# Folded bias rows summed by TensorE, two loads issued by ScalarE, and new instruction lists in a four-layer graph network

## The diff under test

The columns (layernorm gains, biases) and the first query weight are issued by ScalarE's DMA queue ahead of its first operation, where SyncE issued them fifth and seventh. For stream 0 of the first layer ScalarE writes the rounded transpose straight from PSUM, and the full-precision one after it. The low parts of the first key and query weight are made by VectorE instead of GpSimd. `bo0` and `bo3` are loaded as one row each onto one partition, and `fold` gets a third matmul that adds the row; VectorE then only copies the result. `b2` comes with the large load of rows. The model's durations are changed, filler matmuls behind 7 us of the model's time are counted by 260 ns instead of 430 ns and rounded up, and all five lists are new.

```diff
+EARLY = ("k0", "q0")
+DIRECT = {(0, "0")}
+BESIDE = {("load_cols", 0, 0, 0), ("w_load", JOB["q0"], 0, 0)}
...
-ROWS = (("bo0", "L0_gnn_bo"), ("b2", "L0_gnn_b2"), ("bo3", "L2_gnn_bo"), ("bo4", "L3_gnn_bo"),
+ROWS = (("bo0", "L0_gnn_bo"), ("bo3", "L2_gnn_bo"), ("b2", "L0_gnn_b2"), ("bo4", "L3_gnn_bo"),
...
+WARMED, FILLER_WARM = 7000, 260
...
     "SP":
-        "load.0.0.1 load.0.0 w_load.0.0 load.1.0 load_cols.0.0 w_load.2.0 w_load.1.0 load_adj.2.0 load_adj.0.0 load.2.0 w_load.3.0 w_load.4.1 "
-        "w_load.4.2 load_rows.0.0 load_adj.1.0 load.3.0 load_adj.3.0 w_load.4.3 w_load.4.0 w_load.5.2 w_load.5.3 w_load.5.1 load_rows.1.0 "
+        "load.0.0 load.0.0.1 w_load.1.0 load_cols.0.0 w_load.0.0 load.1.0 load_adj.0.0 load.2.0 w_load.2.0 load_rows.0.0 w_load.3.0 "
+        "w_load.4.0 load_adj.2.0 load.3.0 load_adj.1.0 w_load.4.2 w_load.4.3 w_load.4.1 load_rows.1.0 w_load.5.2 w_load.5.1 w_load.5.3 "
...
     "PE":
-        "T.0.0 k.0.0 T.1.0 k2.0.0 q.0.0 v.0.0 q2.0.0 v2.0.0 T.2.0 S.0.0 S.0.0.1 S.0.0.2 S.0.0.3 fold.0.0 v.1.0 k.1.0 q.2.0 k.2.0 k2.1.0 "
+        "T.0.0 q.0.0 k.0.0 k2.0.0 q2.0.0 T.1.0 S.0.0 S.0.0.1 S.0.0.2 S.0.0.3 T.2.0 fold.0.0 v.0.0 v2.0.0 k.1.0 q.1.0 k2.1.0 P.0.0 q2.1.0 "
...
     "DVE":
+        "stats.0.0 stats.0.0.1 apply.0.0 apply.0.0.1 w_lo_dve.1.0 w_lo_dve.0.0 stats.1.0 square.0.0 apply.1.0 stats.2.0 floor.0.0 bias.0.0 "
...
     "POOL":
-        "consts.0.0 rstd.0.0.1 rstd.0.0 w_lo_pool.0.0 rstd.1.0 T_rest.0.0 w_lo_pool.1.0 w_lo_pool.2.0 rstd.2.0 v_low.0.0 T_rest.2.0 "
+        "consts.0.0 rstd.0.0 rstd.0.0.1 T_rest.0.0 rstd.1.0 rstd.2.0 w_lo_pool.2.0 T_rest.1.0 w_lo_pool.3.0 rstd.3.0 v_low.0.0 add_row.0.0 "
+        "T_rest.2.0 add_row.2.0 norm.0.0 v_low.1.0 w_lo_pool.4.1 T_rest.3.0 w_lo_pool.4.2 rstd.0.mid w_lo_pool.4.3 add_row.0.mid "
...
+            if (s, l) in DIRECT:
+                hi = op("T_hi", s, l, 0, t, ("load_cols", 0, 0, 0))
+                return hi, op("T_rest", s, l, 0, op("T_full", s, l, 0, hi))
...
             count = (start[op] - max(free, since[n])) // FILLER if since else 0
+            if start[op] > WARMED and since:
+                count = -(-max(start[op] - max(free, since[n]), 0) // FILLER_WARM)
...
+                if op in BESIDE:
+                    continue
...
+                    if s == 0:
+                        sp.dma_start(own_rows[0:1, :, :], src.unsqueeze(0)).then_inc(rows_in[0].sem, 16)
+                    else:
+                        sp.dma_start(rows_all[:, FIRST_ROWS:len(ROWS), :], src.unsqueeze(0).broadcast_to([P, src.shape[0], D])).then_inc(rows_in[1].sem, 16)
...
                     for c in range(C):
-                        last = mm(flat(op, D), cols[f"bv{l}"][:, c:c + 1].broadcast_to([P, P]), staged(j, 0)[:, c, :], start=c == 0, stop=c == C - 1)
+                        mm(flat(op, D), cols[f"bv{l}"][:, c:c + 1].broadcast_to([P, P]), staged(j, 0)[:, c, :], start=c == 0, stop=False)
+
+                    last = mm(flat(op, D), ident[0:1, 0:1].broadcast_to([1, P]), own_rows[0:1, 1 if l else 0, :], start=False, stop=True)
...
+            act.dma_start(cols_all[:, :], t["columns"]).then_inc(cols_in.sem, 16)
+            j = JOB["q0"]
+            first = t[JOBS[j][1]].rearrange("(k p) n -> p k n", p=P)
+            act.dma_start(staged(j, 0), chunk(first, j, 0)).then_inc(w_in[slot_of[j, 0, 0]].sem, 16)
...
+                    if (s, l) in DIRECT:
+                        read(u)
+                        act.wait_ge(cols_in.sem, 16)
+                        for c in range(C):
+                            last = activation(xT[s][:, 0, c], halves(u)[:, c], ACT.Identity, bias=cols[SHIFT[l]][:, c:c + 1], scale=cols[GAIN[l]][:, c:c + 1])
+                        last.then_inc(hi_taken.sem, 1)
...
-                elif name == "fold_add":
+                elif name == "fold_out":
                     row = rows[f"bo{l}"]
                     filled_by(("fold", 0, l, 0))
-                    dve.wait_ge(rows_in[1 if l else 0].sem, 16)
-                    taken_by(("fold", 0, l, 0), V.tensor_tensor(row, flat(("fold", 0, l, 0), D), row, ALU.add))
+                    taken_by(("fold", 0, l, 0), V.tensor_copy(row, flat(("fold", 0, l, 0), D)))
```

More of the change, by code:

```diff
@@ L82 @@
            "store": (500, 2150)},
-    "PE": {"T": (436, 601), "k": (956, 1121), "q": (956, 1121), "v": (956, 1121), "S": (1050, 1200), "fold": (860, 1030), "P": (436, 601), "O": (298, 463),
+    "PE": {"T": (436, 601), "k": (956, 1121), "q": (956, 1121), "v": (956, 1121), "S": (1050, 1200), "fold": (1290, 1460), "P": (436, 601), "O": (298, 463),
            "o": (956, 1121), "h": (956, 1121), "y": (956, 1121), "qk": (956, 1121), "S1": (444, 609), "P1": (218, 383),
@@ L89 @@
     "DVE": {"square": (370, 450), "floor": (220, 310), "bias": (370, 450), "edges": (220, 310), "stats": (1080, 1110), "T_lo": (600, 680), "v_rest": (602, 680), "mask": (980, 1110), "P_lo": (598, 677), "O_out": (534, 612), "o_add": (790, 870),
-            "y_add": (609, 692), "mask1": (457, 595), "p_inv": (90, 150), "rescale": (400, 480), "apply": (420, 500), "fold_add": (340, 420), "centre": (400, 480), "w_lo": (600, 682)},
+            "y_add": (609, 692), "mask1": (457, 595), "p_inv": (90, 150), "rescale": (400, 480), "apply": (650, 730), "fold_out": (400, 480), "centre": (400, 480), "w_lo": (600, 682), "w_lo_dve": (600, 690)},
     "POOL": {"consts": (850, 980), "rstd": (720, 720), "affine": (2580, 2680), "add_row": (1240, 1300),
@@ L101 @@
            ("o_add", 0): (600, 680), ("o_add", 3): (600, 680), ("S1", 4): (888, 1053)}
-STEP_APART = {("load", 0): (500, 1900), ("stats", "0"): (600, 630), ("rstd", "0"): (680, 680), ("apply", "0"): (210, 290),
+STEP_APART = {("load", 0): (500, 1900), ("stats", "0"): (600, 630), ("rstd", "0"): (680, 680), ("apply", "0"): (325, 405),
               ("A", 4): (432, 597), ("o_add", 4): (395, 475), ("stats", 4): (600, 630), ("rstd", 4): (680, 680), ("store", 4): (500, 2050)}
-MOVED = {"load": 1350, "load_adj": 600, "load_cols": 200, "load_rows": 6500, "w_load": 900}
-MOVED_FIRST = {("load", 0): 1500, ("load_rows", 0): 1100, **{("w_load", JOB[name]): 1350 for name in ("k0", "q0", "v0", "o0", "w1")}}
+MOVED = {"load": 900, "load_adj": 450, "load_cols": 200, "load_rows": 6000, "w_load": 900}
+MOVED_FIRST = {("load", 0): 1000, ("load", 1): 1400, ("load", 2): 1400, ("load_rows", 0): 100, ("w_load", JOB["k0"]): 1500, ("w_load", JOB["q0"]): 1500, ("w_load", JOB["w1"]): 1300}
 START, COLD = 730, 12500
 HOP = {"SP": 100, "PE": 50, "ACT": 40, "DVE": 40, "POOL": 85}
-SHARED = {"apply": "DVE", "square": "DVE", "floor": "DVE", "bias": "DVE", "edges": "DVE", "rescale": "DVE", "centre": "DVE", "affine": "POOL", "add_row": "POOL", "v_low": "POOL",
+SHARED = {"w_lo_dve": "DVE", "apply": "DVE", "square": "DVE", "floor": "DVE", "bias": "DVE", "edges": "DVE", "rescale": "DVE", "centre": "DVE", "affine": "POOL", "add_row": "POOL", "v_low": "POOL",
           "norm": "POOL", "h_lo": "POOL", "w_lo_pool": "POOL", "T_rest": "POOL"}
@@ L122 @@
     "SP":
[4 rows of a table removed]
[4 rows of a table added]
     "PE":
[19 rows of a table removed]
-    "ACT":
[20 rows of a table removed]
-    "DVE":
[24 rows of a table removed]
-    "POOL":
[10 rows of a table removed]
[19 rows of a table added]
+    "ACT":
[20 rows of a table added]
+    "DVE":
[24 rows of a table added]
+    "POOL":
[10 rows of a table added]
 }
 TAKER = {"T": "T_lo", "k": "k_out", "q": "q_out", "v": "v_rest", "S": "exp", "P": "P_lo", "O": "O_out", "o": "o_add", "h": "gelu",
-         "qk": "qk_out", "S1": "exp1", "P1": "P1_out", "u": "u_out", "A": "o_add", "y": "y_add", "fold": "fold_add"}
+         "qk": "qk_out", "S1": "exp1", "P1": "P1_out", "u": "u_out", "A": "o_add", "y": "y_add", "fold": "fold_out"}
 def graphs(s, l):
@@ L231, in low_of @@
 def low_of(j):
-    return "w_lo" if isinstance(JOBS[j][1], tuple) else "w_lo_pool"
+    return "w_lo" if isinstance(JOBS[j][1], tuple) else "w_lo_dve" if JOBS[j][0] in EARLY else "w_lo_pool"
 def graph():
@@ L269, in graph @@
             l = FOLDED[name]
-            op("fold_add", 0, l, 0, op("fold", 0, l, 0, *loads, ("load_cols", 0, 0, 0)), ("load_rows", 1 if l else 0, 0, 0))
+            op("fold_out", 0, l, 0, op("fold", 0, l, 0, *loads, consts, ("load_cols", 0, 0, 0), ("load_rows", 0, 0, 0)))
     def halved(name, s, l, i, high, low, *deps):
@@ L341, in graph @@
         nx = normalised(s, "0", *load)
-        row = op("add_row", s, "0", 0, *nx, ("fold_add", 0, 0, 0))
+        row = op("add_row", s, "0", 0, *nx, ("fold_out", 0, 0, 0))
         o = attention(s, 0, split(s, "0", *nx, consts))
@@ L345, in graph @@
         nx = normalised(s, "mid", op("o_add", s, 0, 0, o, row))
-        row = op("add_row", s, "mid", 0, *nx)
+        row = op("add_row", s, "mid", 0, *nx, ("load_rows", 1, 0, 0))
         t = split(s, "0m", *nx)
@@ L356, in graph @@
         t = split(s, 3, *x)
-        row = op("add_row", s, 3, 0, ("T", s, 3, 0), ("fold_add", 0, 3, 0))
```

(34 more changed lines are left out.)

## The computation

```python
# layer 0: transformer block, 8 heads of 32
nx = ln(x, ln1_g, ln1_b)
q, k, v = nx @ wq + bq, nx @ wk + bk, nx @ wv + bv
a = softmax(q k^T / sqrt(32) + where(adj > 0, 0.1 * adj * adj, -inf))
x = x + (a v) @ wo + bo
x = x + gelu(ln(x, ln2_g, ln2_b) @ w1 + b1) @ w2 + b2
# layer 1, twice: one head of width 128
a = softmax(masked((x Wq^T + bq)(x Wk^T + bk)^T / sqrt(128)))
x = ln(x + (a x) Wc^T, g, b)
# layer 2: 8 heads of 32
x = ln(x + attention(x) @ Wo + bo, gamma, beta)
# layer 3: one head of width 256
x = ln(x + (softmax(masked((x Wq)(x Wk)^T / 16)) (x Wv)) @ Wo + bo, gamma, beta)
```

## Where the time went without the edit

| what | value |
|---|---|
| median of 3 runs | 238.72 us (238.04 to 239.21) |
| the profiled execution | 240.16 us; its slowest cores span 236.6 us |
| TensorE busy (core of the page) | 218.9 us, 93% |
| VectorE, ScalarE, GpSimd busy | 182.7, 171.8, 127.3 us |
| chain that ended last | TensorE 58%, VectorE 25%, DMA 6% |

### Profiler output for the unedited kernel

How to read it: one execution, slowest core, us unless ns; L and a number is a source line. 1 busy time by engine, 2 the same in 40 slices (tenths; PEclk the granted TensorE clock), 3 DMA queues, 4 the chain that set the end, 5 groups by cost and what they waited for, 6 DMA issues and landing times.

```text
span 236.5 us, 5849 instructions; the slowest of 8 cores (232.7 to 236.6 us)
## 1 busy us (share of the span) xinstructions
PE 218.9 (93%) x2024; PEld 206.2 (87%) x2024; DVE 182.7 (77%) x698; ACT 171.8 (73%) x437; POOL 127.3 (54%) x125
## 2 busy tenths in 40 slices
PE   7797699999999999999999999999999999999770
PEld 7697598899999999998999999998989979988560
DVE  2684999989696334774961489999999999979994
ACT  2594799999997989485669457965987998263420
POOL 3736549496696854824636611233832846768212
PEclk9998999999998999999999889999999999999796
DMA  6743040843003110020300200000020000000007
GB/s 144 213 104 121 3 136 1 235 123 85 11 0 104 32 46 3 0 49 0 91 0 0 84 8 3 3 0 3 0 49 0 3 1 3 1 3 0 0 0 177
DMA packets 10827, 10.86 MB, mean 46 GB/s; under 512 B 816, under 2 KB 10544, under 8 KB 10672
## 3 DMA queue, kind: packets, MB, share of 16 engines
q1 hardware_dynamic: 10800, 10.50, 16.9%
HBM read 9.45 MB, written 1.05 MB: 44 GB/s over the span
## 4 chain that ended last, share of the span: by engine, by line
PE 58%; DVE 25%; DMA 6%; issue 4%; ACT 2%; POOL 1%; SPq 1%; DVEq 0%
PE bank L826 28%; PE bank L972 9%; DVE bank L1147 5%; PE bank L913 4%; PE bank L938 4%; PE bank L1002 4%; DMA rows_all<-in_rows 3%; DVE stats L1182 3%; DMA stage<-in_L_gnn_wq 3%; PE bank L932 2%; PE bank L951 2%; DVE p L1143 2%; PE bank L988 2%; DVE x L1251 2%; DVE xn L1209 2%
## 5 line engine op out<-in xcount | busy, mean ns | idle before, releaser
L1147 DVE CUSTOM_DVE_ANT_0 bank<-bank,bias 128x128 f32<-128x128 f32 x152 | 39.0, 322 | 12.5 <-PE bank L988 10.6
L771 POOL TENSOR_TENSOR rstd<-var_eps,minus_half 128x2 f32<-128x2 f32 (+1 forms) x26 | 17.8, 684 | 44.5 <-DVE var_eps L1189 43.9
L1079 ACT ACTIVATE e<-bank,neg_max 128x128 f32<-128x128 f32 x128 | 37.1, 417 | 5.1 <-DVE neg_max L1147 5.1
L826 PE MATMUL bank<-xT,w_w 128*128 128x256 f32 x240 | 36.2, 294 | 0.6 <-DVE xT L1143 0.2
L826 PEld LDWEIGHTS bank<-xT,w_w 128*128 128x128 f32 x240 | 31.4, 194 | 1.6 <-DVE xT L1143 1.0
L826 PE MATMUL bank<-w_o,xT 128*128 128x256 f32 x192 | 29.7, 291 | 0.0
L1143 DVE TENSOR_TENSOR p<-bank,p 128x512 f16<-128x512 f32 x32 | 21.5, 682 | 9.7 <-ACT p L1084 9.7
L972 PE MATMUL bank<-w_w,hT 128*128 128x256 f32 x192 | 28.4, 289 | 0.0
L806 POOL TENSOR_TENSOR hT<-h,hT 128x512 fp32r<-128x512 f32 x16 | 20.6, 1291 | 12.2 <-ACT hT L1100 12.2
L826 PE MATMUL bank<-xT,w_k 128*128 128x256 f32 x144 | 24.2, 289 | 2.1 <-DVE rows_all L1205 1.4
L826 PE MATMUL bank<-xT,w_q 128*128 128x256 f32 x144 | 25.9, 298 | 0.2 <-ACT xT L1044 0.2
(11 more groups left out here) (93 smaller groups left out, 536.1 us busy)
## 6 DMA issues: line engine op xcount, KB each, us to landing
stage<-in_L_gnn_w SPq DMA_DIRECT2D x8, 256.0 KB, 3.8
rows_all<-in_rows SPq DMA_DIRECT2D x1, 1280.0 KB, 11.3
x<-in_x SPq DMA_DIRECT2D x3, 256.0 KB, 6.3
out<-x SPq DMA_DIRECT2D x3, 256.0 KB, 4.1
adj<-in_adj SPq DMA_DIRECT2D x4, 128.0 KB, 7.1
stage<-in_L_gnn_WcT SPq DMA_DIRECT2D x2, 256.0 KB, 2.7
stage<-in_L_gnn_Wo SPq DMA_DIRECT2D x2, 256.0 KB, 3.1
x<-in_x SPq DMA_DIRECT2D x2, 128.0 KB, 2.7
```

Of the source, the lines that this page charges most:

```text
L771: nc.gpsimd.tensor_tensor(rstd[s][:, g], var_eps[s][:, g], minus_half[:, g], ALU.pow).then_inc(rstd_ready.sem, 1)
L826: last = mm(dst, *pair, start=n == m == c == 0, stop=n == len(PAIRS) - 1 and c == C - 1, skip_group_check=True)
L1079: last = activation(e[:, item(s, l, i) % E_RING, g, :], by_block(u)[:, g], ACT.Exp, scale=-1.0, bias=neg_max[turn(s, l)][:, b, n:n + 1])
L1147: return V.tensor_tensor_reduce(out=scores, in0=scores, in1=mask, op0=ALU.add, op1=ALU.min, scale=-scale, scalar=least, accum_out=neg)
```

## Measured

The kernel now needs 3.4% less time.

The changed kernel takes 230.7 us, the median of 4 runs (229.58 to 232.25), against 238.87 us before (238.04 to 239.21). The ratio is 0.9658, with a 95% interval of 0.9586 to 0.973: 8.2 us less. The median before is that of four runs here, 238.72 us with the first three. Some executions of either kind of kernel fell into a slower state, with one die at a lower clock, and the medians here leave such executions out.

The account below looks back on a forecast made before the run. The prediction took the start to bound the kernel until the scores of stream 0, and TensorE from there on. First scores 7 us sooner, less 2.2 us moved and 0.3 us, gave 238.7 - 4.5 = 234.2 us, range 231.0 to 237.2.

Parts of the forecast that it names:

- a gain at the start reaches the end one for one: Whole kernel: some 4.8 us saved before the stretch bound by TensorE, which runs from the scores of stream 0 on.
- the transposes end near 6.6 us: Start: without the wait for columns and with the rounded transpose first, the transposes were to end near 6.6 us.
- the first product comes 2 us sooner: Start: one pair of activations (1.02 us) after the transposes puts the first product near 7.7 us, before at 9.70 us.
- The wait for the columns: Start: ScalarE's wait, ended by the columns only at 7.96 us, was to be taken away by the change.
- the first scores come 7 us sooner: Start: first scores of stream 0 estimated at 13 us, where they started at 19.96 us before.
- the moved work: About 2.2 us of TensorE work only moved behind the scores: the value product, 1.43 us, and a transpose or two.
- the fold lies beside the path: The fold's third matmul was to lie beside the path that sets the start.
- The two weight rests: VectorE's low parts of two weights, 0.6 us each, said to lie beside the path of the start.
- more fillers hold the clock: Start: more filler matmuls were to hold TensorE's clock, helping the first scores to 13 us; no size of its own.
- The price of 0.3 us for extra fillers: About 0.3 us taken off the gain for the extra fillers and for reshuffled waits.
- The feared way to slower: GpSimd's early add of b2 waits for the late large load of rows: 240.5 us; chance of slower 0.06.

## Looking back

### Why the prediction was wrong in size

**Two separate gains make up the 8.2 us, and the prediction had only one of them.** Take as TensorE's work its busy time without the filler matmuls, times the granted clock. Until 30 us of this work are done, the mean of the eight cores gains 3.4 us; behind 195 us of it, of about 206 in all, 3.7 us. The middle is the same on one die, and 1.3 us on average are a lower clock of die 1 in that one profile.

- *That a gain at the start reaches the end one for one, and that nothing else changes: this step failed.* The forecast put its 4.8 us "in front of a stretch bound by TensorE" and gave the last steps nothing. For the middle it held (167.8 us for the same 165 us of work, before and after, on an undisturbed die). But the last 11 us of TensorE's work wait for a chain over VectorE and ScalarE. There VectorE did an add and then centred rows of a finished stream, 1.90 us, between the scores of the next stream and the mask that they needed. On every core TensorE idled for 1.42 to 1.44 us behind this (on core 3 at 218.9 us). On five cores the clock then fell to half: the granted clock of core 3 between 220 and 225 us read 0.66. With the order of the last steps alone put into the kernel before, it took 235.91 us against 239.86, and the wait was gone on all cores; with the old order put back into the changed kernel, 235.15 us, and the wait was back on all. By the ratios this order is worth 3.7 us. The page before already had TensorE busy for 7 tenths and its clock at 7 tenths in the slice from 219 to 225 us; these digits deserved a term.
- *That the transposes end near 6.6 us and, with the columns there, the first product comes 2 us sooner, near 7.7 us: not so.* It came at 7.8 to 9.0 us on the eight cores, a mean of 8.5, where before it came at 8.8 to 10.0 us, a mean of 9.3. The wait for the columns did end, but before it was 0.6 us on the mean and not the 1.4 us of core 2, the one that was read. Writing the rounded transpose first saved another 0.65 us. Against both, the transposes themselves now ended at 7.4 us on the mean, where before they ended at 6.9: the second half of the first stream's `x` landed at 4.7 us instead of 3.8 beside the two loads that ScalarE issues. With both loads issued by SyncE again, third and fourth in its list, that half landed at 3.8 us, the transposes ended at 6.7 us, the first product came at 7.4 to 8.6 us, and the kernel took 229.85 us: issuing them from ScalarE is worth nothing.
- *That the first scores come 7 us sooner: mis-sized, because one core was read.* Core 2, where they start at 19.96 us, had idled and then run at a granted clock of 0.50. Over the cores the first scores came at 15.9 to 20.0 us before (a mean of 17.0) and at 13.6 to 14.8 us after (14.3): 2.7 us sooner. For core 2, the measure above gives 5.3 us until 30 us of work, near the forecast's 4.8; for the mean of the cores it gives 3.4.
- *That the start's gain is what the scores gain, less the moved work: near the measured size by luck.* From 2.7 us, less the value product (which took 1.70 us in the changed kernel and not 1.43), little would be left. The rest of the 3.4 us was not in the sum: TensorE's idle time between 20 and 30 us fell from 2.5 to 0.2 us, and its lower clock at the start, which cost 1.4 us, is gone.
- *That the fold lies beside the path: true of the new matmul, but not of the load that it replaces.* In the kernel before, VectorE's sum of the bias rows waited up to 4.2 us for their broadcast load, with masks of the first scores behind it in its list. With that load issued earlier and nothing else changed, the kernel took 238.42 us against 240.17, 1.2 us less by the ratio, and TensorE's idle time between 20 and 30 us fell to 1.2 us. The two weight rests on VectorE took 0.69 us each and not 0.6. The load is a part of the 3.4 us of the start. The rest comes with the new start as a whole, in which TensorE also idles less between 8 and 16 us (1.8 us before, 0.5 after). It was not tried which of the new order, the direct half, the weight rests on VectorE, the earlier place of the query weight and the new assignment of banks carries it.
- *That more fillers hold the clock: refuted.* Without the new filler rule the changed kernel took 230.85 us, at full clock on all cores until TensorE's last product; with the rule alone the old kernel took 239.37 us against 240.01, and its clock still fell to half near 223 us on six cores. What differs between the two is the lists, and with them TensorE's waits.
- *The price of 0.3 us for extra fillers* can't be seen: with and without them the times agree within their intervals.
- *The feared way to slower*, GpSimd stalled by the large load of rows, did not come: the load landed in 10.2 us, near 31 us, and GpSimd's first operation that needs it ran at 39 to 40 us. It never waited for it.

The Trainium skill, page "TensorE: Matmul & The Clock Gate", Part 1, "What's actually happening", has TensorE's clock gated to half by idling and released by activity. The trace agrees in part: the clock fell to half behind waits at the start and near 218 us, and never where TensorE was kept busy; but of the eight cores with the same wait of 1.4 us near 218 us, three kept the full clock.

### What to carry to other kernels

A pipeline that is bound by one engine in its middle is bound by latency at both ends: cost each end by its own waits, and read all cores there, for the one on the page may have the worst start. In the last steps, see that no operation that only has to be done by the end stands between the input of an operation that the busiest engine waits for and that operation; here the order of the last steps alone was worth 3.7 us of 240. An operation that waits for a load must not stand in an in-order list between two that the path needs, however short it is itself. A load that is issued sooner can make another one land later: look at which of them the first operation really waits for.

### What was not expected of the hardware

- A granted clock of 0.81 on all four cores of die 1, with TensorE busy all the time (core 5, 128 to 140 us; 13.1 us long on cores 4 and 5, 6.9 us on cores 6 and 7), and back to 1.00 behind it. The Trainium skill, page "TensorE: Matmul & The Clock Gate", Part 1, "Seeing it yourself", tells of a peak-current limit that takes a whole die to 13/16 of the clock under dense matmuls and holds it while the load lasts. The figure and the whole die agree with the trace; the holding does not: the clock came back under the same load, and the changed kernel's cores had TensorE busy for 148.2 of the 150 us from 60 to 210 us, at 1.00 throughout. The measurement decides.
- Two centrings of VectorE took 1.90 us on every core while GpSimd added rows for 1.54 to 1.56 us, against 0.87 us for such a pair without it; GpSimd's add took 1.29 us in the median. On core 3 the second centring took 1.50 us of it, from 217.44 us on, when the add had run since 217.11 us. In the changed kernel the second centring began 0.26 us ahead of the add, and the pair took 0.91 us. The Trainium skill, page "SBUF — State Buffer", section "SBUF: two separate sides", has a port pair that VectorE and GpSimd take in turn and hold for a whole instruction; the trace agrees with a wait of that kind.
- The loads issued by ScalarE landed sooner than those issued by SyncE, the columns by about 3 us and the query weight by 0.7 us on the mean, and yet the kernel gained nothing: the load of `x` that was under way with them landed 1.0 us later.
